# A graph layer's middle stage: run tables read once, ranking in 91 steps, digit loads in five pieces

**Profiler page.** How to read it: one execution, slowest core, us unless ns; L and a number is a source line. 1 busy time by engine, 2 the same in 40 slices (tenths; PEclk the granted TensorE clock), 3 DMA queues, 4 the chain that set the end, 5 groups by cost and what they waited for, 6 DMA issues and landing times. The chain is left out here.

```text
span 1358.4 us, 28331 instructions
## 1 busy us (share of the span) xinstructions
PE 1134.7 (84%) x9095; PEld 937.3 (69%) x9095; DVE 936.1 (69%) x2811; ACT 879.4 (65%) x1889; POOL 842.8 (62%) x828
## 2 busy tenths in 40 slices
PE   1564899878999689999489957998989999989996
PEld 0352678756788567887367846787768877778785
DVE  7678748669477694785166415777678787877784
ACT  1412878669777697878368965575656766666674
POOL 3005757757477574777467627777667777777770
PEclk9975899979999899999689987999989999999998
DMA  5231557866468664666478835899989999999972
GB/s 123 50 93 51 142 140 189 202 182 169 127 179 201 194 171 127 180 179 179 135 217 264 242 109 165 287 320 303 297 284 313 317 317 309 315 311 304 314 247 105
DMA packets 136245, 283.65 MB, mean 209 GB/s; under 512 B 28452, under 2 KB 84150, under 8 KB 135606
## 3 DMA queue, kind: packets, MB, share of 16 engines
q0 software_dynamic: 45056, 108.54, 29.8%
q1 hardware_dynamic: 76980, 122.09, 29.3%
q10 hardware_dynamic: 14066, 51.21, 9.6%
HBM read 198.78 MB, written 106.69 MB: 225 GB/s over the span
## 5 line engine op out<-in xcount | busy, mean ns | idle before, releaser
L468 POOL DMA_INDIRECT xg<-in_x_dram,gidx x416 | 448.5, 1078 | 314.0 <-DVE gidx L704 120.1
L489 POOL DMA_INDIRECT yw<-y_by_slot,wbeg_i x392 | 383.9, 979 | 165.3 <-issue 144.7
L1267 ACT ACTIVATE sel<-sel,wgt 128x128 f32<-128x128 f16 x784 | 336.7, 512 | 198.0 <-DVE wgt L884 188.1
L928 PE MATMUL pY<-W,hT 128*128 x1664 | 441.0, 389 | 13.9 <-ACT yb L1247 10.9
L928 PEld LDWEIGHTS pY<-W,hT 128*128 128x128 f32 x1664 | 290.8, 195 | 42.7 <-issue 19.3
L1233 ACT ACTIVATE h<-xg,nmr,rstd 128x256 f32<-128x256 f32 x416 | 246.6, 593 | 18.5 <-DVE nmr L746 18.5
L1247 ACT ACTIVATE yb<-pY 128x512 f32<-128x512 f32 x208 | 124.3, 597 | 133.7 <-PE pY L928 105.7
L1055 PE MATMUL pT<-identf,h 128*128 128x128 f32 x832 | 166.9, 283 | 50.5 <-ACT hT L1240 47.7
L928 PE MATMUL pY<-yw,sel 128*128 128x256 f32 (+1 forms) x784 | 198.6, 397 | 1.6
L928 PE MATMUL pT<-yw,sel 128*128 128x256 f32 x784 | 196.8, 394 | 1.3
L732 DVE BATCH_NORM_STATS2 st<-xg 128x6 f32<-128x256 f32 x416 | 162.8, 413 | 20.3 <-DMA xg<-in_x_dram,gidx 19.4
(11 more groups left out here) (210 smaller groups left out, 1442.9 us busy)
## 6 DMA issues: line engine op xcount, KB each, us to landing
y_by_slot<-yb SPq DMA_DIRECT2D x208, 258.0 KB, 3.2
xs<-in_x_dram SPq DMA_DIRECT2D x97, 512.0 KB, 7.4
out_dram<-ob ACTq DMA_DIRECT2D x97, 512.0 KB
ST<-digits SPq DMA_DIRECT2D x4, 2734.4 KB
xg<-in_x_dram,gidx POOLq DMA_INDIRECT x416, 3.7
yw<-y_by_slot,wbeg_i POOLq DMA_INDIRECT x392, 5.9
W<-in_L_gnn_weights_dram SPq DMA_DIRECT2D x2, 896.0 KB, 14.1
ST<-digits SPq DMA_DIRECT2D x4, 195.3 KB
```

Source lines behind the costliest of these rows:

```text
L468: pool.indirect_dma_start(xg[:, k, :], None, x, bass.IndirectOffsetOnAxis(ap=gidx[:, c:c + 1], axis=0), bounds_check=last_node, oob_is_err ...
L489: pool.indirect_dma_start(yw[0:CAP, j, w, :, :].rearrange("p r c -> p (r c)"), None, y_dram[:, :], bass.IndirectOffsetOnAxis(ap=wbeg_i[0:C ...
L928: return pe.matmul(o, a, b, skip_group_check=True, **k)
L1267: act.activation(sel[:, s % 2, a, :], sel01[:, s % 3, :, a], ACT.Copy, scale=wgt[:, s % 2, a:a + 1]).then_inc(s_sel, 1)
```

**Timings so far.**

| | before |
|---|---|
| time, median of 3 runs | 1361.78 us (1360.81 to 1369.45) |
| the profiled execution's own time | 1359.81 us |
| its span in the trace | 1358.4 us |
| TensorE busy, matmul | 1134.7 us (84%) |
| VectorE busy | 936.1 us (69%) |
| ScalarE busy | 879.4 us (65%) |
| GpSimd busy | 842.8 us (62%) |
| first and last issue of a chunk's gather | 114.1 and 772.9 us |
| mean granted TensorE clock | 0.936 |

**Computes.**

```python
h = jnp.maximum(_layernorm(x, axis=-1), 0.0)
row, col = (edge_index[0], edge_index[1])            # src, dst
index = row * N_EDGE_TYPE + edge_type
gathered = h[col]
sums = jax.ops.segment_sum(gathered, index, num_segments=n * N_EDGE_TYPE)
cnt = jax.ops.segment_sum(jnp.ones((index.shape[0],), h.dtype), index, num_segments=n * N_EDGE_TYPE)
mean = sums / jnp.maximum(cnt, 1.0)[:, None]
return x + mean.reshape(n, -1) @ weights             # weights: (7 * 256, 256)
```

**Modification.** The run tables are read into 32 partitions with three DMAs instead of into four copies with twelve; VectorE copies them out to the four quarters as before. The ticks of a ranking are moved together, so that it ends at tick 90 instead of 98. A group's digits are loaded in five pieces of a fifth each, for groups 2 and 3 at the stores of every eighth chunk (48 to 80 of a group) instead of all at chunk 64, and each of the five comparisons waits for its own piece. The gather ring `xg` is cleared by ten ScalarE copies instead of one GpSimd memset.

```diff
-    TICKS = 99
+    TICKS = 91
...
-                boffX = sb("boffX", [P, NB], F32, tables)
+                boffX = sb("boffX", [32, NB], F32, tables)
...
-            def digits_in(g):
+            def digits_in(g, q):
                 sp.wait_ge(s_hl[g], 48)
                 if g > 0:
                     sp.wait_ge(s_look, NLOOK * g)
                     sp.wait_ge(s_gram, NGRAM * g)
+                c = slice(q * TG * EP // 5, (q + 1) * TG * EP // 5)
                 for a, (lo, hi) in enumerate(((0, HI), (HI, HI + 8), (HI + 8, KS))):
-                    sp.dma_start(ST[lo:hi, 0:TG * EP], hl_dram[a, g:g + 1, :].to_broadcast([hi - lo, TG * EP])
-                                 ).then_inc(s_st, 16)
+                    sp.dma_start(ST[lo:hi, c], hl_dram[a, g:g + 1, c].to_broadcast([hi - lo, TG * EP // 5])
+                                 ).then_inc(s_st[q], 16)
...
-            digits_in(0)
+            for q in range(5):
+                digits_in(0, q)
...
-                for w in range(4):
-                    q = slice(32 * w, 32 * w + RUNS + 1)
-                    sp.dma_start(boffX[q, :], run_dram[0, 0:RUNS + 1, 0:NB]).then_inc(s_rget, 16)
-                    sp.dma_start(acX[q, :], run_dram[1, 1:RUNS + 2, 0:NB]).then_inc(s_rget, 16)
-                    sp.dma_start(apX[q, :], run_dram[1, 0:RUNS + 1, 0:NB]).then_inc(s_rget, 16)
+                q = slice(0, RUNS + 1)
+                sp.dma_start(boffX[q, :], run_dram[0, 0:RUNS + 1, 0:NB]).then_inc(s_rget, 16)
+                sp.dma_start(acX[q, :], run_dram[1, 1:RUNS + 2, 0:NB]).then_inc(s_rget, 16)
+                sp.dma_start(apX[q, :], run_dram[1, 0:RUNS + 1, 0:NB]).then_inc(s_rget, 16)
...
-                if (2 * i + 2) % CH == 64 and 2 <= (2 * i + 2) // CH + 2 < GROUPS:
-                    digits_in((2 * i + 2) // CH + 2)
+                if (2 * i + 2) % CH in (48, 56, 64, 72, 80) and 2 <= (2 * i + 2) // CH + 2 < GROUPS:
+                    digits_in((2 * i + 2) // CH + 2, ((2 * i + 2) % CH - 48) // 8)
...
-            for t, val in ((xg, 0.0), (gkey, -1.0)):
+            for t, val in ((gkey, -1.0),):
...
-                v.wait_ge(s_st, 48 * (g + 1))
+                v.wait_ge(s_st[q], 48 * (g + 1))
...
-                if 38 <= k < 38 + 4 * NLOOK and k % 4 == 2:
-                    pick(g, (k - 38) // 4)
-                if k == 64:
+                if 36 <= k < 36 + 3 * NLOOK and k % 3 == 0:
+                    pick(g, (k - 36) // 3)
+                if k == 56:
                     slots(g)
-                if 65 <= k < 65 + 3 * NEB:
+                if 57 <= k < 57 + 3 * NEB:
...
-                if k == 98:
+                if k == 90:
                     decode(g)
...
-                if 26 <= k < 26 + NGRAM:
-                    gram(g, k - 26)
+                if 22 <= k < 22 + NGRAM:
+                    gram(g, k - 22)
...
-                if 36 <= k < 36 + 4 * NLOOK and k % 4 == 0:
-                    look(g, (k - 36) // 4)
-                if 68 <= k < 68 + 3 * NEB:
-                    permute(g, (k - 68) // 3, (k - 68) % 3)
+                if 35 <= k < 35 + 3 * NLOOK and k % 3 == 2:
+                    look(g, (k - 35) // 3)
+                if 60 <= k < 60 + 3 * NEB:
+                    permute(g, (k - 60) // 3, (k - 60) % 3)
...
+            act.wait_ge(s_init, 3)
+            for n in range(R // 2):
+                act.activation(xg[:, 2 * n:2 * n + 2, :].rearrange("p k c -> p (k c)"), zeros16[:, :], ACT.Copy
+                               ).then_inc(s_xclear, 1)
```

More of the change, by code:

```diff
@@ L173, in gnn_kernel @@
             with ExitStack() as tables:
-                boffX = sb("boffX", [P, NB], F32, tables)
-                acX = sb("acX", [P, NB], F32, tables)
-                apX = sb("apX", [P, NB], F32, tables)
+                boffX = sb("boffX", [32, NB], F32, tables)
+                acX = sb("acX", [32, NB], F32, tables)
+                apX = sb("apX", [32, NB], F32, tables)
                 boffT = sb("boffT", [P, NS], F16, tables)
@@ L228, in gnn_kernel @@
         s_init = sem("s_init")
+        s_xclear = sem("s_xclear")
         s_vset = sem("s_vset")
@@ L232, in gnn_kernel @@
         s_hl = [sem(f"s_hl{g}") for g in range(GROUPS)]
-        s_st = sem("s_st")
+        s_st = [sem(f"s_st{q}") for q in range(5)]
         s_stc = sem("s_stc")
@@ L307, in gnn_kernel @@
         CONSTS = 13
-        INITS = 11
+        INITS = 10
         steps_all = range(-LEAD, NCH + 6)
@@ L347, in _ @@
             sp.dma_start(y_dram[ROWS:ROWS + 2, :], frow[0:2, :]).then_inc(s_zput, 16)
-            digits_in(1)
+            for q in range(5):
+                digits_in(1, q)
             def store(i):
@@ L465, in gather @@
                     pool.wait_ge(s_init, INITS)
+                    pool.wait_ge(s_xclear, R // 2)
                 if c >= R:
@@ L716, in tick @@
                     remainder(g, k - 26)
-                if 38 <= k < 38 + 4 * NLOOK and k % 4 == 2:
-                    pick(g, (k - 38) // 4)
-                if k == 64:
+                if 36 <= k < 36 + 3 * NLOOK and k % 3 == 0:
+                    pick(g, (k - 36) // 3)
+                if k == 56:
                     slots(g)
-                if 65 <= k < 65 + 3 * NEB:
-                    (hot_slots, hot_chunks, hot_values)[(k - 65) % 3](g, (k - 65) // 3)
-                if k == 98:
+                if 57 <= k < 57 + 3 * NEB:
+                    (hot_slots, hot_chunks, hot_values)[(k - 57) % 3](g, (k - 57) // 3)
+                if k == 90:
                     decode(g)
@@ L777, in run_steps @@
             def run_steps():
-                v.wait_ge(s_rget, 192)
+                v.wait_ge(s_rget, 48)
                 link(v.tensor_tensor(acX[:, :], acX[:, :], apX[:, :], ALU.subtract))
@@ L781, in run_steps @@
                     q = slice(32 * w, 32 * w + 32)
-                    link(v.tensor_copy(boffT[q, :], boffX[q, :].rearrange("p (s w) -> p s w", w=4)[:, :, w]))
-                    link(v.tensor_copy(daT[q, :], acX[q, :].rearrange("p (s w) -> p s w", w=4)[:, :, w]))
+                    link(v.tensor_copy(boffT[q, :], boffX[:, :].rearrange("p (s w) -> p s w", w=4)[:, :, w]))
+                    link(v.tensor_copy(daT[q, :], acX[:, :].rearrange("p (s w) -> p s w", w=4)[:, :, w]))
                 link(v.tensor_copy(hiI[:, 0, :], daT[:, :]))
@@ L1031, in tick @@
                     offsets(g, (k - 20) // 2)
-                if 26 <= k < 26 + NGRAM:
-                    gram(g, k - 26)
-                if 29 <= k < 29 + NGRAM:
-                    rank(g, k - 29)
-                if 36 <= k < 36 + 4 * NLOOK and k % 4 == 0:
-                    look(g, (k - 36) // 4)
-                if 68 <= k < 68 + 3 * NEB:
-                    permute(g, (k - 68) // 3, (k - 68) % 3)
+                if 22 <= k < 22 + NGRAM:
+                    gram(g, k - 22)
+                if 25 <= k < 25 + NGRAM:
+                    rank(g, k - 25)
+                if 35 <= k < 35 + 3 * NLOOK and k % 3 == 2:
+                    look(g, (k - 35) // 3)
+                if 60 <= k < 60 + 3 * NEB:
+                    permute(g, (k - 60) // 3, (k - 60) % 3)
             for k in range(TICKS):
@@ L1217, in tick @@
                     coarse(g, k - 25)
-                if 27 <= k < 27 + NGRAM:
-                    equal(g, k - 27)
+                if 23 <= k < 23 + NGRAM:
+                    equal(g, k - 23)
             for k in range(TICKS):
```

**Forecast.** TensorE, with GpSimd's gathers close behind, was taken to pace the middle stage, whose idle stretches move the end one for one. Gains 13 + 13 + 16 and 3 sum to 45 us: 1362 - 45 = 1317 us, range 1306 to 1332.

**After the run.** The kernel now needs 4.5% less time.

The changed kernel takes 1302.98 us, median of 4 runs (1301.41 to 1307.13), against 1365.35 us in the 4 runs of before that it is compared with. The ratio is 0.9549, 95% interval 0.9504 to 0.9594: about 4.5% faster. The spans of the profiled executions are 1358.4 and 1300.0 us, 58.4 us apart. Three marks in the traces divide that difference: the first and the last start of a gather, and the first start of a fetch of the last stage.

A forecast was written before the change was run, and what follows sets the result against it.

The forecast's parts named there:

- three stalls of the middle stage: TensorE idles 11.3, 11.2 and 19.4 us between about 114 and 795 us, after y stores; all three expected to go.
- gain of 45 us: Whole kernel: 13 + 13 + 16 us from the middle stage and 3 us from group 0's digits, taking 1362 to 1317.
- ScalarE's clearing and the earlier decode buy nothing: Gather-ring clear and ranking's end: no gain, as no gather waits at the undisturbed boundary and the clear was not binding.
- the wait for the digits: Before the first gather: group 0's hot rows no longer wait 3.0 us for the whole load, a gain of 3 us.
- lower clock after each: After each middle-stage stall TensorE ran at reduced clock, 0.68 in ten microseconds, worth about 3 us.
- 13 + 13 + 16: Microseconds counted for the three middle-stage TensorE stalls, with GpSimd capping the return.
- the third stall: TensorE idles 19.4 us while SyncE issues twelve run-table loads for 22 us; GpSimd idled 14.36 us; counted as 16.
- The run tables, counted as 16: Middle stage: cutting twelve run loads to three, about 1 us, removes the 19.4 us TensorE stall; 16 us counted.
- the digits, counted as 26: Middle stage: digit loads in fifths hold stores about 5 us instead of 24, removing two TensorE stalls, 13 us each.
- the stores stand in SyncE's queue behind the digit load: First middle-stage stall and its twin: stores queue behind a 2.7 MB load, five issues taking 24.71 us.

**Why the prediction was wrong.**

The forecast was 1317 us, range 1306 to 1332; 1302.98 us was measured. It was right that the kernel would be faster, and that three stalls of the middle stage would go. Its gain of 45 us was too small by 13.4 us of the 58.4 us that the profiles show, and one of its mechanisms was not the right one.

**The main cause of the measured outcome** is that these stalls of the middle stage are gone: first to last gather fell from 658.8 to 610.6 us, 48.2 of the 58.4. With the digit loads of groups 2 and 3 whole again that stretch took 32.8 us more, with the run tables read four times again 20.3 us more, and with the old 99 steps 1.9 more. The parts overlap a little, as their sum, 55.0, is above 48.2.

**The step that failed most: "ScalarE's clearing and the earlier decode buy nothing."** The prediction gave the stage ahead of the first gather 3.0 us, the wait for the digits; it gained 10.7. With the gather ring cleared by GpSimd again the first gather came 4.33 us later, with 99 steps again 2.8 us later. The clear was judged by who waits for it, and nobody did: the memset was done at 10.9 us, long before its semaphore was asked for. But VectorE's first operation on the edges ran beside it for 5.99 us, against 1.64 without it, and the whole ranking of group 0 hangs on that operation. The rows stood in the timeline of the kernel before (start, us, instruction):

```profile
5.65 5.99 DVE L531 TENSOR_SCALAR t_a<-src_i 100x500 int32<-100x500 int32 x1 [3.89 <-DMA dst_i<-in_dst_dram]
...
6.55 4.36 POOL L455 MEMSET xg<- 128x5120 f32 x1
10.86 0.52 POOL L455 MEMSET gkey<- 128x512 f32 x1
...
12.39 0.42 DVE L534 TENSOR_SCALAR t_a<-src_i 100x500 int32<-100x500 int32 x1
```

The first operation took fourteen times as long as its like on the same number of elements a little later. The Trainium skill, "SBUF — State Buffer", section "Who interferes with whom", says that such VectorE operations can use a second pair of ports that belongs to GpSimd too, and that whoever loses it is blocked in full, while ScalarE waits for nobody. This case's trace agrees: with the clear on ScalarE (2.39 to 7.69 us) the operation ended at 7.34 us, 0.27 us after GpSimd's last memset and before ScalarE's last copy.

The new order of the ranking's ticks was judged by the last one, the decode, and there the forecast was right: with only the old order put back, the gathers of groups 1 to 3 still waited for no indices. What it missed is that for group 0 the same ticks are the order of the work itself. Which of the moved ticks gives the 2.8 us was not tried.

**Mis-sized: the three stalls, counted as 42 us, gave 48.2.** The prediction read 11.3, 11.2 and 19.4 us of idle TensorE in them and about 3 us of lower clock after each, 51 us together, and cut that to 13 + 13 + 16 by GpSimd's pace. The cut was too deep: the third stall was cut by GpSimd's longest wait there, 14.36 us, but between 640 and 690 us GpSimd waited eight times, 19.6 us in all, for `h`, ScalarE's normalised rows, which free the places of the gather ring. Over the middle stage GpSimd's idle time before gathers fell from 17.4 + 117.1 + 76.8 = 211.3 us (waits for later groups' indices, for `h`, and issue) to 79.4 + 81.7 = 161.1 us, 50.2 us less. The run tables, counted as 16, cost 20.3 when undone; the digits, counted as 26, cost 32.8.

**Wrong in its mechanism: "the stores stand in SyncE's queue behind the digit load."** The row that was read as five store issues of 24.71 us adds the waits between them to the issues. The waits of the kernel before, SyncE's from 240 to 300 us and VectorE's from 250 to 300 us, say otherwise:

```profile
SPq L354 <- ACT yb L1247: 37.1, 15, 4.9
```

```profile
DVE st L732 <- DMA xg<-in_x_dram,gidx: 8.5, 2, 6.3
...
DVE yb L755 <- DMA y_by_slot<-yb: 6.2, 1, 6.2
```

SyncE mostly waited for products; of the stores' issues in that time the median took 0.37 us and the longest 5.03. VectorE waited for gathered rows to land as well as for a store.

With the whole load moved to ScalarE's queue the middle stage still took 27.5 us more than in the changed kernel, against 32.8 with it on SyncE's, and stores still took up to 24.3 us to land. Cut into five and issued at one time on ScalarE's queue, it let stores land within 9.7 us. So it was mainly the load's packets, 20 KB on average, that took the engines' time from stores with packets of 1 KB. Cutting the rows alone took 12.4 of the 27.5 us away; of the 15.1 left, which come from the slowest of five executions, up to 12.4 can be the two stretches of 6.29 and 6.10 us in which ScalarE issued the pieces instead of computing. The load is 3.10 MB a group; the 2.7 MB are the largest of its three DMAs.

The Trainium skill, "DMA: Bandwidth & Descriptors", section "Queues, rings and completion order", says that an engine takes its queues in turn and drains a whole packet of one before it goes to the next. By that rule, if its packets are those that the trace counts, long packets on one queue crowd out short ones on another; the trace agrees in direction, with 54.3% of the engines for the load and 9.9% for the stores, which became 50.9% and 21.3% when the packets were a fifth as long.

For the run tables the mechanism was the one forecast: nine more small loads in SyncE's own stream put the stores off by some 21 us, with less than half of the engines busy.

The digits' 3.0 us of group 0 are likely to have come as forecast: that wait is gone, and 10.7 - 4.33 - 2.8 leaves 3.6 us, but no run put group 0's whole load back alone. It also stays open how the 15.1 us of five pieces at one time divide between ScalarE's issuing and the burst itself. Whether five pieces at one time on SyncE's queue would have done as well as spreading was not tried.

**What to carry to other kernels.**

Before a clear or a copy is called hidden, look at how long the other engines' operations beside it take, not only at who waits for it: an operation many times longer than its like (here 5.99 us against 0.42) is a wait that no list of waits shows. When small stores stall beside a large load, measure the landing times with the load on another queue before putting it down to order; if they stay long (here up to 24.3 us), cut the load's rows, so that its packets are nearer in size to those that must pass. Many small DMAs in the stream that issues the stores hold the stores back by the sum of their issue times (here some 21 us), so read a table once and copy it out on an engine.

**What the runs showed of the hardware.**

- A VectorE operation on 100 x 500 int32, whose like took 0.42 us a little later, took 5.99 us while GpSimd worked through a row of instructions without a gap; it ended 0.27 us after the last of them. It did not get done between two of them.
- Beside a load of 3.10 MB in packets of 20 KB on average, on a queue of its own, stores on another queue landed after up to 24.3 us and gathers after up to 20.2 us; with packets of 4 KB on average it was 9.7 and 7.8 us.
- Fifteen DMA issues took ScalarE 6.29 us, 0.42 us each, in which it made no activation.
- Of twelve run-table loads of 44 KB in one stream the first four were issued in about 0.3 us each, the later ones in 2.0 to 3.7 us each. Why is not shown.
